# GpSimd's input products of a Mamba scan: four of 512 columns with a signal each, in place of two of 1024

## The chip, the cores and the metric

One core of a Trainium2 chip. The metric is the device time of one launch, in microseconds. One program runs a whole two-layer network on 1024 tokens of width 256.

## What is computed

The network is attention, a sparsified feed-forward layer, a Mamba layer and a mixture of experts, each followed by a residual sum and a layer norm. The change lies in the Mamba layer. Cut to what matters:

```python
dt = softplus(dt_low @ dt_proj_w.T + dt_proj_b)     # (T, 512)
A = -exp(A_log)                                     # (512, 16)
def step(h, inp):                                   # over the 1024 tokens
    x_t, dt_t, B_t, C_t = inp
    dA  = exp(dt_t[:, :, None] * A[None])
    dBx = dt_t[:, :, None] * B_t[:, None, :] * x_t[:, :, None]
    h = h * dA + dBx
    y = einsum('bdn,bn->bd', h, C_t)
```

There are 512 channels and 16 states per channel. The changed instructions make dBx.

## The kernel before, in words

The channels lie on partitions in KI = 4 blocks k of 128, the tokens in NH = 2 halves h of TH = 512 columns. The scan goes over i = 0 to 31: half h = i // 16, state n = i % 16. For each i:

- **SyncE (SP)** spreads row n of B over the partitions (`spread_b`, L537 to L544, into one of two buffers) and row n of C (`spread_c`, L554). The load of B for i waits until the products of i - 2 are made (L543).
- **GpSimd (POOL)** makes dBx = dtx * B in `state_input(i)` (L636 to L645): two instructions, blocks 0 and 1 and then blocks 2 and 3, 128x1024 each (L643), where dtx = dt * x was made before (`times_x`, L632). Each signals `dBx_ready` once. dBx has two buffers, so from i = 2 on a product waits for the scans of i - 2 that read the same blocks (L642). Then `times_c(i)` (L653, 128x512) multiplies block 0 of the new state by C, once the first scan of i is done.
- **ScalarE (ACT)** makes dA of block k in PSUM (L1330), two buffers, each waiting for the scan of two blocks earlier; it also copies C to PSUM (L1290).
- **VectorE (DVE)** runs four scans (L1707, 128x512), each with dA from PSUM and dBx from SBUF, and one product of blocks 1 to 3 with C (L1720, 128x1536, one operand in PSUM).
- **TensorE (PE)** adds the four products to y in PSUM by matmuls with the identity (`accumulate`, L985).

The order on every queue is written by hand. On POOL it is: `times_x(0)`, `state_input(0)`, `inverse_deviation(1, 1)` (L612, then a memset), and then for i = 0 to 31 `state_input(i + 1)` followed by `times_c(i)`; `times_x(1)` comes after i = 14 and a small `inverse_deviation` after i = 22. So the products are made one state ahead of their scans.

Other work is threaded between the scans. These pieces of VectorE are named below:

- ahead of the first scan, `statistics(1, 1)`, whose last instruction is L1512 (128x4), and after the scans of i = 0 `normalise(1, 1)`, four L1518 (128x256, SBUF to SBUF); TensorE transposes their results, ScalarE copies them (`features(1, 1)`), and TensorE then computes the second half's projections (`late_x`, L888) and convolutions (`late_conv`, L925, i = 1 to 4);
- `late_softplus` in i = 10 to 13, after the second scan: L1625 and L1627, 128x512, both operands in SBUF;
- `gate_y(0)` after i = 16: L1679 (an operand in PSUM) and L1685 (both in SBUF), four of each in turn. TensorE's first matmul of i = 16 waits for the last L1679;
- `statistics(2, 0)` and `normalise(2, 0)` (L1512 and L1518 again) after i = 21 and i = 24.

ScalarE takes logarithms for the second half in i = 13 (`softplus_ln`, L1283, with a table load before and one after it), ahead of the dA of i = 14.

Of the kernel before, what the change touches and what calls it, by code (L numbers as in the profile page):

```python
# [23 lines left out]
ALU = mybir.AluOpType  # L24
# [3 lines left out]
P = 128  # L28
T = 1024
NT = T // P  # L30
TH = 512
# [18 lines left out]
KI = DI // P  # L50
NS = 16
# [90 lines left out]
def out_bank(tt):  # L142

    return 0 if tt < TPH else 4 + tt % 2
# [16 lines left out]
def build(nc, a, out, scratch, bc_rows, x_rows, results):  # L161
    ctx = ExitStack()
    with ctx:
# [3 lines left out]
        def sem(name):  # L167
            return ctx.enter_context(nc.semaphore(name))
# [24 lines left out]
        def take(words):  # L193
            lo = at[0]
            at[0] += words
            assert at[0] <= ARENA, at[0]
            return arena[:, lo:lo + words]
# [101 lines left out]
        dtx = take(KI * T).rearrange("p (k t) -> p k t", k=KI)  # L299
# [3 lines left out]
        dBx = take(2 * KI * TH).rearrange("p (b k t) -> p b k t", b=2, k=KI)  # L303
# [4 lines left out]
        b_of = lambda i: early_b[:, i % 2, :] if i < NS else b_sb[:, i % 2, :]  # L308
# [114 lines left out]
        dBx_ready = sem("dBx_ready")  # L423
        scanned = sem("scanned")
# [55 lines left out]
        def _(sp):  # L480
# [56 lines left out]
            def spread_b(i):  # L537

                h, n = divmod(i, NS)
                if n == 0:  # L540
                    sp.wait_ge(rows_out[h], DMA)
                if i >= 2:
                    sp.wait_ge(dBx_ready, 2 * (i - 1))  # L543
                sp.dma_start(b_of(i), bc_rows[h, n:n + 1, :].broadcast_to([P, TH])).then_inc(b_loaded[i % 2], DMA)  # L544

            def spread_c(i):
# [8 lines left out]

            write_rows(0)
            spread_b(0)
            spread_b(1)
            spread_c(1)
            sp.wait_ge(down_ready, NT)  # L560
# [32 lines left out]
        def _(pool):  # L593
# [42 lines left out]
            def state_input(i):  # L636

                h, n = divmod(i, NS)
                pool.wait_ge(b_loaded[i % 2], (i // 2 + 1) * DMA)
                for k in (0, 2):  # L640
                    if i >= 2:
                        pool.wait_ge(scanned, KI * (i - 2) + k + 2)  # L642
                    nc.gpsimd.tensor_tensor(dBx[:, i % 2, k:k + 2, :], dtx[:, k:k + 2, h * TH:(h + 1) * TH],  # L643
                                            b_of(i).unsqueeze(1).broadcast_to([P, 2, TH]),
                                            ALU.mult).then_inc(dBx_ready, 1)  # L645

            def times_c(i):

# [767 lines left out]
        def _(dve):  # L1416
# [47 lines left out]
            for n, entry in enumerate(MAX):  # L1464
                phase = entry[0]
                h, g = PHASES[phase]
# [35 lines left out]
            def add_residual(source, layer, tt):  # L1502
                nc.vector.tensor_tensor(y_tok[:, tt, :], source, x_tok[:, tt, :], ALU.add).then_inc(y_ready, 1)
                tile_statistics(layer, tt)

            def statistics(layer, h):

                dve.wait_ge(tile_stats, layer * NT + (h + 1) * TPH)
                for tt in range(h * TPH, (h + 1) * TPH):
                    last = nc.vector.bn_aggr(mv[:, tt, :], stats[:, tt, :])  # L1510
                link(last)
                nc.vector.tensor_scalar(mv[:, h * TPH:(h + 1) * TPH, 1], mv[:, h * TPH:(h + 1) * TPH, 1], EPS, None,  # L1512
                                        ALU.add).then_inc(stats_ready, 1)

            def normalise(layer, h):
                dve.wait_ge(rstd_ready, layer * NH + h + 1)
                for tt in range(h * TPH, (h + 1) * TPH):
                    nc.vector.tensor_scalar(x_tok[:, tt, :], y_tok[:, tt, :], mv[:, tt, 0:1], rstd[:, tt:tt + 1],  # L1518
                                            ALU.subtract, ALU.mult).then_inc(norm_ready, 1)
# [101 lines left out]
            def late_softplus(k):  # L1621

                t = slice(TH, T)
                dve.wait_ge(sp_w_ready, KI + k + 1)
                link(nc.vector.scalar_tensor_tensor(out=late_e[k % 2], in0=late_w[:, k, :], scalar=-1.0, in1=late_e[k % 2],  # L1625
                                                    op0=ALU.add, op1=ALU.subtract))
                nc.vector.tensor_tensor(dt_[:, k, t], dt_[:, k, t], late_e[k % 2], ALU.subtract).then_inc(sp_d_used, 1)  # L1627

            def late_dt():
                dve.wait_ge(sp_d_used, KI)  # L1630
                for k in range(KI):
                    dve.wait_ge(sp_ln, KI + k + 1)
                    nc.vector.tensor_tensor(dt_[:, k, TH:T], dt_[:, k, TH:T], late_w[:, k, :], ALU.add).then_inc(dt_done, 1)
# [34 lines left out]
            def gate_y(h):  # L1668

                t = slice(h * TH, (h + 1) * TH)  # L1670
                dve.wait_ge(dBx_ready, 2 * (h + 1) * NS)
                for k in range(KI + 1):
                    if k < KI:
                        if h:
                            dve.wait_ge(y_last, k + 1)
                        elif k == 0:
                            dve.wait_ge(y_acc, NS)
                            dve.wait_ge(y_acc_pool, NS)
                        nc.vector.scalar_tensor_tensor(out=dtx[:, k, t], in0=xa[:, k, t], scalar=cc("skip", k),  # L1679
                                                       in1=ps[:, 4 + k, :], op0=ALU.mult, op1=ALU.add).then_inc(y_part, 1)  # L1680
                    if h and k == 1:
                        dve.wait_ge(gates_ready, 1)
                    if k:
                        dve.wait_ge(y_part, h * KI + k)
                        nc.vector.tensor_tensor(dtx[:, k - 1, t], dtx[:, k - 1, t], sz[:, k - 1, t], ALU.mult).then_inc(ym_ready, 1)  # L1685
# [4 lines left out]
            def subtract_maximum(h):  # L1690
                tts = slice(h * TPH, (h + 1) * TPH)
                logits = ps[:, 6 if h else 0, 0:NT * E].rearrange("p (t e) -> p t e", t=NT)[:, tts, :]
                dve.wait_ge(logit_ready, h + 1)
                link(nc.vector.tensor_reduce(r_max[:, tts], logits, AX.X, ALU.max))
                nc.vector.tensor_tensor(r_p[:, tts, :], logits, r_max[:, tts].unsqueeze(2).broadcast_to([P, TPH, E]),
                                        ALU.subtract).then_inc(r_sub, 1)

            for i in range(NH * NS):
                h, n = divmod(i, NS)
                if i >= 2:  # L1700
                    dve.wait_ge(pmul_done, i - 1)
                    dve.wait_ge(h_kept, min(i - 1, NS))
                for k in range(KI):
                    if k % 2 == 0:
                        dve.wait_ge(dBx_ready, 2 * i + k // 2 + 1)
                    dve.wait_ge(dA_ready, KI * i + k + 1)
                    nc.vector.tensor_tensor_scan(hs[:, i % 2, k, :], ps[:, 2 + k % 2, :], dBx[:, i % 2, k, :],  # L1707
                                                 h_last[:, k, n:n + 1] if h else 0.0, ALU.mult, ALU.add).then_inc(scanned, 1)
                    if k == 1 and 0 <= i - 10 < KI:
                        late_softplus(i - 10)  # L1710
                    if k == 1 and i == NS - 2:
                        late_dt()
                if i == 0:
                    normalise(1, 1)
                dve.wait_ge(scanned, KI * (i + 1))
                dve.wait_ge(c_ready, i + 1)
                if i >= 2:
                    dve.wait_ge(y_acc, i - 1)
                if i < NH * NS - 1:
                    nc.vector.tensor_tensor(hc[:, i % 2, 1:KI, :], hs[:, i % 2, 1:KI, :],  # L1720
                                            ps[:, 1, :].unsqueeze(1).broadcast_to([P, KI - 1, TH]), ALU.mult).then_inc(cmul_done, 1)
                else:
                    for k in range(1, KI):
                        nc.vector.tensor_tensor(hc[:, i % 2, k, :], hs[:, i % 2, k, :], ps[:, 1, :], ALU.mult).then_inc(cmul_done, 1)
                if i == NS:
                    gate_y(0)
                if i >= NS + 1 and i < NS + 1 + TPH:
                    tt = i - NS - 1
                    dve.wait_ge(mout_ready, tt + 1)
                    add_residual(ps[:, out_bank(tt), 0:D], 2, tt)  # L1730
                if i == NS + 5:
                    statistics(2, 0)
                if i == NS + 8:
                    normalise(2, 0)
                if i == NS + 15:
                    subtract_maximum(0)
            gate_y(NH - 1)
            def choose(h):

# [257 lines left out]
```

## Time and profile before

| | us |
|---|---|
| median of 3 runs (lowest, highest) | 722.88 (722.41, 723.7) |
| profiled execution | 723.47 |
| its span in the trace | 721.7 |
| mean granted TensorE clock in it | 0.925 |

The span runs from the first instruction recorded to the end of the last; 1.8 us of the execution's time lie around it. Engines are PE, PEld (weight loads), DVE, ACT, POOL and SP. Busy time is the time in which instructions of an engine are executing. An instruction that cannot go on because something that it needs is held by another counts as busy, for it has begun: the profile shows that as a longer duration, not as idle time. Times in the rows are counted from the start of the span. The scan runs from 311.9 to 561.2 us.

### The profile page before, as it was taken

How to read it: one execution, taken by the hardware profiler on the slowest of the kernel's cores; microseconds unless marked ns; L12 is line 12 of the kernel's file. 1: busy time of each engine (PE TensorE's matmuls, PEld its weight loads, DVE VectorE, ACT ScalarE, POOL GpSimd, SP SyncE). 2: the span in 40 equal slices, each digit the busy share in tenths (PEclk: the TensorE clock that was granted, in tenths of full speed). 3: DMA queues.
4: the chain of work that ended last, by engine and by line, in shares of the span. 5: the costliest groups of instructions: out<-in, count | busy, mean ns of one | idle time of the engine just before them, and what ended most of it. 6: DMA issues, size and time to landing. Idle time of an engine off the chain costs nothing.

```text
span 721.7 us, 8140 instructions
## 1 busy us (share of the span) xinstructions
PE 592.9 (82%) x2534; PEld 313.7 (43%) x2534; DVE 521.3 (72%) x834; ACT 325.7 (45%) x612; POOL 292.8 (41%) x204
## 2 busy tenths in 40 slices
PE   5789999989998989929997776677577999899950
PEld 2455444435543743614432222342133677577740
DVE  1778978844446679788889999999999858233226
ACT  2315576657323134516576565244454442333313
POOL 1000000020200000396887668688886001677634
PEclk9979999999999999868999789798989999999985
DMA  4869200000200000121212113121321493333323
GB/s 157 213 174 268 100 2 3 2 2 1 95 1 0 1 0 5 45 67 59 84 63 91 59 45 109 53 85 60 97 86 36 134 269 115 95 103 100 99 92 135
DMA packets 25824, 57.80 MB, mean 80 GB/s; under 512 B 4179, under 2 KB 10067, under 8 KB 24276
## 3 DMA queue, kind: packets, MB, share of 16 engines
q1 hardware_dynamic: 20919, 46.95, 21.4%
q0 software_dynamic: 3232, 8.23, 3.7%
q10 hardware_dynamic: 1632, 2.10, 1.0%
q8 instruction: 22, 0.36, 0.2%
q14 instruction: 19, 0.16, 0.1%
HBM read 47.73 MB, written 9.44 MB: 79 GB/s over the span
## 4 chain that ended last, share of the span: by engine, by line
PE 45%; DVE 34%; issue 10%; ACT 5%; POOL 3%; DMA 2%; DVEq 0%; POOLq 0%; SPq 0%; ACTq 0%
DVE arena L1707 15%; PE ps L870 6%; PE ps L1126 5%; PE ps L786 5%; DVE arena L1479 4%; PE ps L771 4%; PE ps L1144 4%; PE ps L753 3%; PE ps L880 3%; PE ps L985 2%; PE ps L704 2%; PE ps L1046 1%; DVE x_tok L1518 1%; PE ps L888 1%; POOL arena L643 1%
## 5 line engine op out<-in xcount | busy, mean ns | idle before, releaser
L985 PE MATMUL ps<-arena,ident 128*128 128x512 f32 x256 | 135.5, 671 | 51.8 <-DVE arena L1720 39.0
L643 POOL TENSOR_TENSOR arena<-arena 128x1024 f32<-128x1024 f32 x64 | 151.6, 2388 | 14.9 <-DVE arena L1707 11.5
L1707 DVE TENSOR_TENSOR_SCAN arena<-ps,arena 128x512 f32<-128x512 f32 x128 | 150.2, 1232 | 2.9 <-ACT ps L1330 2.9
L1330 ACT ACTIVATE ps<-arena,cols 128x512 f32<-128x512 f32 x128 | 87.7, 688 | 111.2 <-DVE arena L1707 111.2
L1188 ACT ACTIVATE arena<-ps 128x512 f32<-128x512 f32 (+1 forms) x152 | 81.5, 577 | 65.8 <-PE ps L774 50.3
L985 PEld LDWEIGHTS ps<-arena,ident 128*128 128x128 f32 x256 | 51.8, 212 | 129.5 <-issue 56.7
L1479 DVE TENSOR_REDUCE arena<-ps 128x1 f32<-128x512 f32 (+3 forms) x152 | 91.1, 655 | 15.9 <-PE ps L756 8.6
L599 POOL DMA_DIRECT2D arena<-arena x8 | 4.7, 582 | 147.3 <-DVE arena L1474 147.3
L753 PE MATMUL ps<-arena 96*128 96x512 bf16 (+3 forms) x192 | 59.4, 346 | 4.6 <-DVE arena L1479 4.3
L870 PE MATMUL ps<-x_feat,arena 128*128 128x512 f32 x128 | 56.6, 594 | 3.2 <-DVE arena L1579 1.9
L1720 DVE TENSOR_TENSOR arena<-arena,ps 128x1536 f32<-128x1536 f32 x31 | 54.4, 1754 | 4.9 <-PE ps L985 4.0
L771 PE MATMUL ps<-arena 99*128 99x512 bf16 (+3 forms) x192 | 56.7, 330 | 1.1 <-DVE arena L1447 0.9
L653 POOL TENSOR_TENSOR arena<-arena 128x512 f32<-128x512 f32 x32 | 37.8, 1182 | 39.5 <-DVE arena L1707 35.3
L612 POOL TENSOR_TENSOR rstd<-mv,minus_half 128x4 f32<-128x4 f32 x8 | 8.5, 1067 | 105.8 <-DVE mv L1512 105.6
L677 POOL DMA_INDIRECT arena<-x_rows,arena x31 | 30.1, 970 | 42.7 <-DVE arena L1824 33.5
L1126 PE MATMUL ps<-arena 128*128 x124 | 43.5, 474 | 0.4 <-ACT arena L1389 0.4
L1896 DVE TENSOR_TENSOR arena<-arena,ps 128x176 f32<-128x176 f32 x31 | 10.5, 338 | 46.0 <-ACT arena L1396 46.0
L786 PE MATMUL ps<-arena 128*32 128x512 f32 (+3 forms) x384 | 41.6, 507 | 0.0
L888 PE MATMUL ps<-x_feat,arena 128*128 128x512 f32 x64 | 32.7, 661 | 6.6 <-ACT arena L1246 2.6
L684 POOL DMA_INDIRECT results<-arena x31 | 30.5, 984 | 18.0 <-DVE arena L1903 11.0
L870 PEld LDWEIGHTS ps<-x_feat,arena 128*128 128x128 f32 x128 | 24.0, 190 | 30.7 <-issue 29.0
L753 PEld LDWEIGHTS ps<-arena 96*128 96x128 bf16 x192 | 19.0, 100 | 42.1 <-DVE arena L1479 33.1
(201 smaller groups left out, 956.7 us busy)
## 6 DMA issues: line engine op xcount, KB each, us to landing
arena<-bc_rows SPq DMA_DIRECT2D x64, 256.0 KB, 3.3
arena<-in_w_gu SPq DMA_DIRECT2D x4, 1408.0 KB
scratch<-arena SPq DMA_DIRECT2D x8, 384.0 KB, 3.4
arena<-scratch SPq DMA_DIRECT2D x16, 192.0 KB, 4.2
arena<-in_w_dn SPq DMA_DIRECT2D x4, 704.0 KB
arena<-scratch SPq DMA_DIRECT2D x16, 128.0 KB, 4.1
arena<-results SPq DMA_DIRECT2D x4, 512.0 KB, 5.1
x_feat<-in_x_feat ACTq DMA_DIRECT2D x4, 256.0 KB, 5.8
```

The costliest lines, as they stand in the source:

```text
L643: nc.gpsimd.tensor_tensor(dBx[:, i % 2, k:k + 2, :], dtx[:, k:k + 2, h * TH:(h + 1) * TH], b_of(i).unsqueeze(1).broadcast_to([P, 2, TH]), ...
L753: mm = nc.tensor.matmul(ps[:, bank, c:c + w], q_st[0:KROWS, h, head, (tt % TPH) * P:(tt % TPH + 1) * P], k_st[0:KROWS, half, head, 0:w], s ...
L771: mm = nc.tensor.matmul(ps[:, RB + n % RB, c:c + w], k_st[0:KX, st // TPH, head, (st % TPH) * P:(st % TPH + 1) * P], q_st[0:KX, h, head, T ...
L786: mm = nc.tensor.matmul(ps[VC * j:VC * (j + 1), 6 + phase % 2, TH - w:TH], v_aug[:, st, G * g + j, :], probs[:, r % 3, j, 0:w], start=(st ...
L870: mm = nc.tensor.matmul(ps[:, bank, :], w[:, k, b, :], x_feat[:, k, h * TH:(h + 1) * TH], start=(k == 0), stop=(k == KD - 1))
L985: mm = nc.tensor.matmul(ps[:, 4 + k, :], ident[:, :], hc[:, i % 2, k, :], start=(n == 0), stop=(n == NS - 1))
L1126: mm = nc.tensor.matmul(ps[:, m % 2, 0:2 * EI], slot_xf[:, m % 2, k, :], w_gu[:, bass.ds(expert, 1), k, :], start=(k == 0), stop=(k == KD ...
L1188: nc.scalar.activation(probs[:, r % 3, js[0]:js[-1] + 1, 0:w], ps[:, RB + n % RB, 0:w * len(js)].rearrange("p (j t) -> p j t", t=w), ACT.E ...
L1330: nc.scalar.activation(ps[:, 2 + k % 2, :], dt_[:, k, h * TH:(h + 1) * TH], ACT.Exp, scale=a_neg[:, k, n:n + 1]).then_inc(dA_ready, 1)
L1479: nc.vector.tensor_reduce(nmax[:, half, tt, js[0]:js[-1] + 1], ps[:, n % RB, 0:w * len(js)].rearrange("p (j t) -> p j t", t=w), AX.X, ALU.max,
L1707: nc.vector.tensor_tensor_scan(hs[:, i % 2, k, :], ps[:, 2 + k % 2, :], dBx[:, i % 2, k, :], h_last[:, k, n:n + 1] if h else 0.0, ALU.mult ...
L1720: nc.vector.tensor_tensor(hc[:, i % 2, 1:KI, :], hs[:, i % 2, 1:KI, :], ps[:, 1, :].unsqueeze(1).broadcast_to([P, KI - 1, TH]), ALU.mult). ...
```

## The change

`state_input` makes the four blocks in four instructions of 128x512, each with its own signal, and its wait for an earlier scan is by block. The counts in the other waits on `dBx_ready` follow: SyncE's load of B, `gate_y`, and the scans, each of which now waits for its own block.

```diff
@@ spread_b, on SyncE
                 if i >= 2:
-                    sp.wait_ge(dBx_ready, 2 * (i - 1))
+                    sp.wait_ge(dBx_ready, KI * (i - 1))
@@ state_input, on GpSimd
                 pool.wait_ge(b_loaded[i % 2], (i // 2 + 1) * DMA)
-                for k in (0, 2):
+                for k in range(KI):
                     if i >= 2:
-                        pool.wait_ge(scanned, KI * (i - 2) + k + 2)
-                    nc.gpsimd.tensor_tensor(dBx[:, i % 2, k:k + 2, :], dtx[:, k:k + 2, h * TH:(h + 1) * TH],
-                                            b_of(i).unsqueeze(1).broadcast_to([P, 2, TH]),
-                                            ALU.mult).then_inc(dBx_ready, 1)
+                        pool.wait_ge(scanned, KI * (i - 2) + k + 1)
+                    nc.gpsimd.tensor_tensor(dBx[:, i % 2, k, :], dtx[:, k, h * TH:(h + 1) * TH], b_of(i), ALU.mult).then_inc(dBx_ready, 1)
@@ gate_y, on VectorE
-                dve.wait_ge(dBx_ready, 2 * (h + 1) * NS)
+                dve.wait_ge(dBx_ready, KI * (h + 1) * NS)
@@ the scans, on VectorE
                 for k in range(KI):
-                    if k % 2 == 0:
-                        dve.wait_ge(dBx_ready, 2 * i + k // 2 + 1)
+                    dve.wait_ge(dBx_ready, KI * i + k + 1)
                     dve.wait_ge(dA_ready, KI * i + k + 1)
```

## Rows read from the trace of the kernel before

**Rows 1.** The page, part 1: busy us (share of the span) and instructions
```profile
PE 592.9 (82%) x2534; PEld 313.7 (43%) x2534; DVE 521.3 (72%) x834; ACT 325.7 (45%) x612; POOL 292.8 (41%) x204
```
**Rows 2.** Stretches of the scan: length, busy us by engine, granted clock, DMA share, GB/s
```profile
325.60:330.20 4.60, 4.59 (x6) 2.01 (x7) 3.96 (x4) 3.87 (x8) 2.59 (x2) 0.50 0.04 8
330.20:335.40 5.20, 5.20 (x14) 2.33 (x13) 5.17 (x5) 3.81 (x8) 3.30 (x2) 1.00 0.33 95
345.00:365.00 20.00, 20.00 (x48) 8.86 (x47) 18.30 (x15) 11.22 (x21) 16.92 (x10) 1.00 0.26 79
376.10:388.60 12.50, 11.97 (x26) 4.01 (x24) 12.41 (x10) 9.30 (x18) 10.57 (x6) 1.00 0.27 89
520.90:553.40 32.50, 24.13 (x61) 10.51 (x60) 32.33 (x26) 17.22 (x27) 28.20 (x15) 0.89 0.26 88
```
**Rows 3.** Costliest groups from 305 to 565 us: busy, mean ns, idle before
```profile
L643 POOL TENSOR_TENSOR arena<-arena 128x1024 f32<-128x1024 f32 x64 | 151.6, 2388 | 14.9 <-DVE arena L1707 11.5 <-DMA arena<-bc_rows 2.8 <-issue 0.2
L1707 DVE TENSOR_TENSOR_SCAN arena<-ps,arena 128x512 f32<-128x512 f32 x128 | 150.2, 1232 | 2.9 <-ACT ps L1330 2.9
```
**Rows 4.** Single lines over the whole span: duration ns min/median/max, first and last start
```profile
L1512 DVE TENSOR_SCALAR mv<-mv x8: 170/170/1614, 178.7 to 714.1; 128x4 f32<-128x4 f32 x8
L1518 DVE TENSOR_SCALAR x_tok<-y_tok,mv,rstd x32: 400/408/2427, 180.0 to 716.6; 128x256 f32<-128x256 f32 x32
L1685 DVE TENSOR_TENSOR arena<-arena x8: 676/686/2170, 453.0 to 567.9; 128x512 f32<-128x512 f32 x8
L632 POOL TENSOR_TENSOR arena<-arena x8: 1259/1676/1712, 301.0 to 436.0; 128x512 f32<-128x512 f32 x8
L653 POOL TENSOR_TENSOR arena<-arena x32: 1085/1204/1292, 317.8 to 557.9; 128x512 f32<-128x512 f32 x32
```
**Rows 5.** Timeline around `normalise(1, 1)`: start us, us, engine, line, operation
```profile
309.60 2.34 POOL L643 TENSOR_TENSOR arena<-arena 128x1024 f32<-128x1024 f32 x1
310.35 1.61 DVE L1512 TENSOR_SCALAR mv<-mv 128x4 f32<-128x4 f32 x1
316.35 1.61 DVE L1518 TENSOR_SCALAR x_tok<-y_tok,mv,rstd 128x256 f32<-128x256 f32 x1
317.76 1.14 POOL L653 TENSOR_TENSOR arena<-arena 128x512 f32<-128x512 f32 x1
318.87 2.38 POOL L643 TENSOR_TENSOR arena<-arena 128x1024 f32<-128x1024 f32 x1
318.98 2.43 DVE L1518 TENSOR_SCALAR x_tok<-y_tok,mv,rstd 128x256 f32<-128x256 f32 x1
321.33 2.43 DVE L1518 TENSOR_SCALAR x_tok<-y_tok,mv,rstd 128x256 f32<-128x256 f32 x1
```
**Rows 6.** Timeline of `late_softplus` in i = 10, the first of four alike
```profile
391.14 2.75 POOL L643 TENSOR_TENSOR arena<-arena 128x1024 f32<-128x1024 f32 x1
391.72 2.72 DVE L1627 TENSOR_TENSOR arena<-arena 128x512 f32<-128x512 f32 x1
```
**Rows 7.** Timeline between i = 13 and i = 14: ScalarE's first dA, VectorE's first scan
```profile
426.55 1.30 ACT L1330 ACTIVATE ps<-arena,cols 128x512 f32<-128x512 f32 x2
427.99 1.22 DVE L1707 TENSOR_TENSOR_SCAN arena<-ps,arena 128x512 f32<-128x512 f32 x1
```
**Rows 8.** Timeline of `gate_y(0)`
```profile
451.71 2.35 POOL L643 TENSOR_TENSOR arena<-arena 128x1024 f32<-128x1024 f32 x1 [2.76 <-DMA arena<-bc_rows]
453.00 1.60 DVE L1685 TENSOR_TENSOR arena<-arena 128x512 f32<-128x512 f32 x1
454.01 2.79 POOL L643 TENSOR_TENSOR arena<-arena 128x1024 f32<-128x1024 f32 x1
455.18 2.17 DVE L1685 TENSOR_TENSOR arena<-arena 128x512 f32<-128x512 f32 x1
```
**Rows 9.** Timeline at the start of `normalise(2, 0)`
```profile
513.96 2.36 POOL L643 TENSOR_TENSOR arena<-arena 128x1024 f32<-128x1024 f32 x1
515.56 0.91 DVE L1518 TENSOR_SCALAR x_tok<-y_tok,mv,rstd 128x256 f32<-128x256 f32 x1
```

## The prediction

> **What bounds the kernel now.** I read the page's busy shares first, then the scan in stretches, then the groups, then durations line by line, then single instructions of VectorE and GpSimd side by side. TensorE is busy for 82% of the span and VectorE for 72% [rows 1], but that is a mean over stages. In the scan, TensorE is the bound up to about i = 6: there it is busy for 20.00 of 20 us and VectorE for 18.30 [rows 2]. After that VectorE is: 12.41 of 12.50 us, and 32.33 of 32.50, which is five states at 6.50 us each [rows 2]. GpSimd, whose instructions change, is never the bound: in those five states it is busy for 28.20 of 32.50 us and idles 0.86 us in each [rows 2]. The scans waited 2.9 us in all, for ScalarE and never for GpSimd [rows 3]. So an earlier signal per block, taken by itself, buys nothing.
>
> What matters is in the durations. L1512 takes 0.17 us, L1518 0.41 and L1685 0.68 in the median, but up to 1.61, 2.43 and 2.17 [rows 4]. The long ones stand beside a GpSimd product and end with it. L1512 begins at 310.35 and ends at 311.96; the product beside it ends at 311.94. The third L1518 ends at 321.41, 0.16 behind the product that ends at 321.25; it had begun at 318.98, as soon as the 1.14 us product with C ahead of it had ended at 318.90 [rows 5]. L1627 ends at 394.44, 0.55 behind a product that ends at 393.89 [rows 6], and the first two L1685 do likewise, at 454.60 behind 454.06 and at 457.35 behind 456.80 [rows 8]. VectorE's operations on SBUF operands alone cannot run beside a GpSimd product: they wait for the one that has begun and then go ahead of the next, though that one is already queued (the product of 454.01 loses 0.44 us to L1685) [rows 8]. Each such operation thus pays the rest of ONE product, and the change halves the product.
>
> **How long a half product takes.** No row shows it. Below, half of 2.35 us, 1.18; the shortest GpSimd product of 512 columns took 1.09. Above, L632, which reads the same kinds of operands, takes 1.26 when undisturbed, and L653 at most 1.29 [rows 4, 5]. I take 1.26, from the nearest row. Consecutive products overlap by 0.04 (2.34 long, and 309.60 to the next end), so four are spaced by 1.22 and end 4.92 us after the first begins, against 4.66 for two.
>
> [...]
>
> **The change part by part.** First, `normalise(1, 1)`. The products of i = 0 begin at 307.30, 2.30 ahead of the second [rows 5]. With four, the third ends at 307.30 + 2 x 1.22 + 1.26 = 311.00, and L1512, issued at 310.35, ends at 311.02: 0.94 us earlier. The scans follow, so the first L1518 is issued at 316.35 - 0.94 = 315.41. GpSimd begins i = 1 at 313.16 plus 0.28 = 313.44 (0.28: its four products end later by so much; 313.16 is 318.87 less the pair's 4.60 and L653's 1.11); its products end at 314.70, 315.92, 317.14 and 318.36, and L653 at 319.46. The four L1518 end 0.15 behind one each: 316.07, 317.29, 318.51, 319.61. Before, the last ended at 323.76 [rows 5]. Gain 4.14 us. TensorE's transposes, ScalarE's copy and the projections hang on it, and TensorE is the bound behind them, so all of it is on the path.
>
> Second, TensorE's clock. It restarted its dense work at 325.6 at the lower level (granted 0.50, 1.2 GHz) and was granted full speed (2.4 GHz) at 330.2, 4.6 us on [rows 2]. If that lag holds, nothing is lost; if the rise stays where it is, 4.1 us more run at half speed, 2.1 us lost. I take 0.3, near the first end, because the rise followed the restart.
>
> Third, `late_softplus`, four times. L1625 holds GpSimd up by 0.40 (2.75 against 2.35), so the first half product ends at 391.14 + 1.26 + 0.40 = 392.80 and L1627 0.55 later, 393.35, against 394.44: 1.09 us [rows 6]. At i = 13 the cover ends. ScalarE's first dA of i = 14 comes behind its logarithms and a table load and ends about 427.24 (426.55 and half of 1.30, with their overlap), and the scan of 427.99 would be wanted at 426.90 [rows 7]; it starts at about 427.34, so 0.65 of 1.09 is kept. Sum: 3 x 1.09 + 0.65 = 3.92 us. `late_dt` in i = 14 meets L632, which stays as it is.
>
> Fourth, `gate_y(0)`. Half products end at 452.97 and 454.19. The first L1685, issued at 453.00, is just behind the first boundary and ends at 454.74, 0.14 later than before. The third half product, held 0.44 by it, ends at 455.85, and the second L1685 at 456.40 instead of 457.35. Gain 0.95 us [rows 8], for VectorE and, through the fourth L1679 behind it, for TensorE, which waits for that one.
>
> Fifth, what gets worse. A VectorE step that waits for the END of the products of a state ends 0.26 to 0.3 later. The first L1518 of `normalise(2, 0)`, issued 1.60 us into a product and ended 0.15 behind it, is one [rows 9], the L1512 of i = 21 another: 0.55 us in all. The product with C queues behind four instructions instead of two, 0.26 later, but GpSimd idles 0.86 us a state [rows 2]. SyncE's load of B waits for all four, 0.26 later, for a state that comes one state on. The 64 new waits on VectorE cost nothing: half of the 128 scans carry one now, and none idles for GpSimd [rows 3]; nor do those on GpSimd (0.2 us of issue over 64) [rows 3].
>
> Sum: 4.14 - 0.3 + 3.92 + 0.95 - 0.55 = 8.2 us, off the profiled 723.47: 715.3. The median of the runs is 0.6 lower: 714.7. With half products of 1.18 us the first part is 4.68, the third 3 x 1.17 + 0.65 = 4.16, the fourth 1.15 and the fifth nothing: 9.7 us, 713.2.
>
> **The rivals.** (a) Less, by the place of the boundaries. A VectorE step pays up to one half product more or less by where it is issued; the first L1685 misses a boundary by 0.03 us. If the first L1518 misses one too (1.22 less), `gate_y` gives nothing (0.95 less) and the clock's rise stays put (1.8 less), 4.2 us are left: 718.7.
>
> (b) No change. A half product could be followed by its twin before VectorE is let in, so that VectorE waits for both as now. Then the waits stay and GpSimd's end is later: 722.9 plus the 0.55 of the fifth part, 723.4. The turn that L1518 and L1685 take between queued products speaks against it [rows 5, 8]; for it, only that half products have not been seen in such a queue.
>
> (c) Slower: GpSimd becomes the bound. A state costs it four spacings and some 1.15 us for the product with C, against 6.50 us. At 1.22 that is 6.03. At 1.50 it is 7.15: 0.65 more in each of 14 states from i = 17 on, 0.90 in three of the first half (12.50 / 2 = 6.25) and 0.48 in five at TensorE's pace (48 matmuls in 20 us, 16 to a state: 6.67), 14.2 us in all, less the 8.2: 728.9 [rows 2]. It decides from a spacing of 1.43 on. L632 took up to 1.71 us [rows 4], but while VectorE's own operations held it up; 1.29 is the most that L653 took.
>
> **How the numbers follow.** A measurement of this kernel can tell about 0.2%, 1.4 us, from no change. I give the forecast 0.66, (a) 0.21, (b) 0.07, (c) 0.06. Faster by over 0.2%: forecast and (a), 0.87. Same: 0.07. Slower: 0.06. The range takes in plain halving with a lucky boundary in `gate_y` (713.2 less 1.2) and (a): 711.8 to 719.2, and leaves out (b) and (c).
>
> **What would show it.** Right: 128x512 products at L643, 128 of them, near 1.26 us; L1627 near 1.6 instead of 2.72; no L1518 above 1.3 and the four ended near 319.6; L1512 near 0.7; the five late states still at 6.50. Wrong: L1627 still above 2.5 (then b), GpSimd without idle time before L653 and scans that wait for it (then c), or the four L1518 short but the projections no earlier.

## The result, and the profile after

The changed kernel takes 715.21 us (median of 4 runs, 714.72 to 716.22) against 722.64 (4 runs, 722.25 to 723.7): a ratio of 0.9897, 95% interval 0.9880 to 0.9914, so 7.4 us faster. The forecast was 714.7 in 711.8 to 719.2. The profiled execution is 714.72 us, its span 712.9, against 721.7.

The groups from 305 to 560 us answer to [rows 3] (L1704 is the scan's line now):

```profile
L643 POOL TENSOR_TENSOR arena<-arena 128x512 f32<-128x512 f32 x128 | 163.6, 1309 | 3.5 <-DMA arena<-bc_rows 3.0
L1704 DVE TENSOR_TENSOR_SCAN arena<-ps,arena 128x512 f32<-128x512 f32 x128 | 150.3, 1232 | 3.3 <-ACT ps L1328 3.2
```

GpSimd does 12.0 us more work (163.6 against 151.6), and the scans still never wait for it. The durations of single lines (minimum, median, maximum; L1510, L1516 and L1683 are the former L1512, L1518 and L1685, and L1625 the former L1627):

```profile
L643 POOL TENSOR_TENSOR arena<-arena x128: 1254/1270/1718, 306.7 to 541.4; 128x512 f32<-128x512 f32 x128
L1510 DVE TENSOR_SCALAR mv<-mv x8: 169/170/730, 178.1 to 705.4; 128x4 f32<-128x4 f32 x8
L1516 DVE TENSOR_SCALAR x_tok<-y_tok,mv,rstd x32: 402/407/1351, 179.4 to 707.9; 128x256 f32<-128x256 f32 x32
L1625 DVE TENSOR_TENSOR arena<-arena x4: 1633/1639/1640, 387.3 to 413.6; 128x512 f32<-128x512 f32 x4
L1683 DVE TENSOR_TENSOR arena<-arena x8: 681/888/1749, 444.6 to 559.6; 128x512 f32<-128x512 f32 x8
```

The medians of L1510 and L1516 are what they were [rows 4]; their maxima fell from 1614 to 730 and from 2427 to 1351 ns. Only operations that met a product changed their length. Most are shorter, but L1683's median rose from 686 to 888 ns, because more of them met a product (see `gate_y(0)` below). A half product, one of 512 columns, takes 1.27 us.

The timeline around `normalise(1, 1)`, against [rows 5]:

```profile
309.13 1.26 POOL L643 TENSOR_TENSOR arena<-arena 128x512 f32<-128x512 f32 x1
309.73 0.69 DVE L1510 TENSOR_SCALAR mv<-mv 128x4 f32<-128x4 f32 x1
313.91 1.27 POOL L643 TENSOR_TENSOR arena<-arena 128x512 f32<-128x512 f32 x1
314.81 0.52 DVE L1516 TENSOR_SCALAR x_tok<-y_tok,mv,rstd 128x256 f32<-128x256 f32 x1
315.13 1.32 POOL L643 TENSOR_TENSOR arena<-arena 128x512 f32<-128x512 f32 x1
315.25 1.35 DVE L1516 TENSOR_SCALAR x_tok<-y_tok,mv,rstd 128x256 f32<-128x256 f32 x1
316.41 1.31 POOL L643 TENSOR_TENSOR arena<-arena 128x512 f32<-128x512 f32 x1
316.52 1.35 DVE L1516 TENSOR_SCALAR x_tok<-y_tok,mv,rstd 128x256 f32<-128x256 f32 x1
317.68 1.14 POOL L651 TENSOR_TENSOR arena<-arena 128x512 f32<-128x512 f32 x1
317.79 1.18 DVE L1516 TENSOR_SCALAR x_tok<-y_tok,mv,rstd 128x256 f32<-128x256 f32 x1
```

Each of the four L1516 ends 0.15 us behind one GpSimd product (the last one behind the product with C, L651): 315.33 behind 315.18, 316.60 behind 316.45, 317.87 behind 317.72, 318.97 behind 318.82. L1510 ends at 310.42, 0.03 behind its product.

Where the 8.8 us between the two profiled spans lie, from the starts of the scans in the two timelines (for instance 388.66 before and 384.22 after for i = 10):

| stretch | before | after | gained | forecast |
|---|---|---|---|---|
| first product to first scan of i = 1 | 18.94 | 14.78 | 4.16 | 4.14 |
| i = 1 to 3 (TensorE's clock) | 13.99 | 14.33 | -0.34 | -0.3 |
| i = 10 to 14 (`late_softplus`) | 39.33 | 35.32 | 4.01 | 3.92 |
| i = 16 to 18 (`gate_y(0)`) | 21.73 | 21.40 | 0.33 | 0.95 |
| i = 21 to 22 and 24 to 25 | 15.56 | 16.05 | -0.49 | -0.55 |

They sum to 7.67 us; all other stretches between scans are equal to 0.01. The remaining 1.1 us lie ahead of the first product (0.6) and behind the scan (0.5), where nothing was changed.

### The profile page after: what moved, and what is told of

Same layout as the page of the kernel before. It is cut to its first block, busy times and chain, and to the rows that moved or that the text cites. A ratio compares the mean times of both kernels' runs of the same rounds, so it can differ in the third digit from the quotient of the medians.

```text
span 712.9 us, 8268 instructions
## 1 busy us (share of the span) xinstructions
PE 592.8 (83%) x2534; PEld 313.5 (44%) x2534; DVE 513.4 (72%) x834; ACT 325.7 (46%) x612; POOL 304.1 (43%) x268
## 4 chain that ended last, share of the span: by engine, by line
PE 45%; DVE 34%; issue 9%; ACT 6%; POOL 2%; DMA 2%; DVEq 0%; POOLq 0%; SPq 0%; ACTq 0%
DVE arena L1704 16%; PE ps L868 6%; PE ps L1124 5%; PE ps L784 5%; DVE arena L1477 4%; PE ps L769 4%; PE ps L1142 4%; PE ps L751 3%; PE ps L878 3%; ACT ps L1328 2%; PE ps L702 2%; PE ps L1044 2%; PE ps L886 1%; DVE arena L1717 1%; DVE arena L1594 1%
## 5 line engine op out<-in xcount | busy, mean ns | idle before, releaser
L643 POOL TENSOR_TENSOR arena<-arena 128x512 f32<-128x512 f32 x128 | 163.6, 1309 | 3.5 <-DMA arena<-bc_rows 3.0
L1704 DVE TENSOR_TENSOR_SCAN arena<-ps,arena 128x512 f32<-128x512 f32 x128 | 150.3, 1232 | 3.3 <-ACT ps L1328 3.2
L651 POOL TENSOR_TENSOR arena<-arena 128x512 f32<-128x512 f32 x32 | 37.9, 1183 | 31.9 <-DVE arena L1704 27.1
```

The source lines that it names most:

```text
L643: nc.gpsimd.tensor_tensor(dBx[:, i % 2, k, :], dtx[:, k, h * TH:(h + 1) * TH], b_of(i), ALU.mult).then_inc(dBx_ready, 1)
```

## The experiments

Each line below gives the medians of the kernel and of the kernel before on the same chip, and the ratio with its 95% interval.

**1. Split, but wait by pairs.** Is it the length of a product or the finer signals?

```diff
-                        pool.wait_ge(scanned, KI * (i - 2) + k + 1)
+                        pool.wait_ge(scanned, KI * (i - 2) + k // 2 * 2 + 2)
...
-                    dve.wait_ge(dBx_ready, KI * i + k + 1)
+                    if k % 2 == 0:
+                        dve.wait_ge(dBx_ready, KI * i + k + 2)
```

> All products are split into four of 512 columns, but every wait on them and every wait of theirs is by pairs of blocks, as before. Theory (VectorE's operations on SBUF alone pay the rest of one GpSimd product, and only the product's length counts): 715.2 us, as the changed kernel, L1625-like steps of late_softplus near 1.64 us. Rival (the finer signals let scans and products start earlier): most of the 7.4 us is lost again, 721 to 723.

713.97 us against 723.76, ratio 0.9886 (0.9859 to 0.9912): the whole gain without one finer wait. L1625 takes 1.64 us as in the changed kernel, and each stretch between scans is within 0.1 us of it. So the rival, that the finer signals give the gain, is out.

**2 to 4. Which products?** A set SPLIT_STATES says for which i the products are split; the others are made in pairs. Counts of `dBx_ready` come from a table.

```diff
-                for k in (0, 2):
+                for k in range(KI) if i in SPLIT_STATES else ():
+                    if i >= 2:
+                        pool.wait_ge(scanned, KI * (i - 2) + k + 1)
+                    nc.gpsimd.tensor_tensor(dBx[:, i % 2, k, :], dtx[:, k, h * TH:(h + 1) * TH], b_of(i), ALU.mult).then_inc(dBx_ready, 1)
+                for k in () if i in SPLIT_STATES else (0, 2):
```

> Only the products of i = 0, 1 and 2 are split, those that run beside L1512 and normalise(1, 1). Theory: the first part of the sum and the clock's term, 4.14 - 0.3 = 3.8 us faster than the kernel before, 718.8. Rival of the finer signals, whose gain would go by the number of split states (3 of 32): 722.0.

719.96 against 723.76, ratio 0.9947 (0.9926 to 0.9967): 3.8 us, as the theory said. In its trace the way from the first product to the first scan of i = 1 is 14.78 us, as in the changed kernel.

> Only the products of i = 12 to 15 are split, those that run beside late_softplus in i = 10 to 13. Theory: the third part of the sum, 3.9 us faster than before, 718.7, with the scan of i = 14 waiting for ScalarE. Rival of the finer signals (4 of 32 states): 721.7.

718.87 against 723.76, ratio 0.9933 (0.9913 to 0.9953): 4.9 us, between 3.4 and 6.3, where 3.9 was expected; in its trace i = 10 to 14 takes 35.32 us instead of 39.33, the 4.01 of the changed kernel.

> All other products are split, i = 3 to 11 and 16 to 31, gate_y(0) among what runs beside them. Theory: gate_y(0) gives up to 0.95 us and the two steps that wait for the last product of a state take 0.55 us: 722.6, between 722.0 and 723.0. Rival of the finer signals (25 of 32 states): 716.8.

723.17 against 723.76, ratio 0.9984 (0.9969 to 0.9999). The other 25 states gain 0.6 us by the median (0.1 to 2.2 by the interval), where the rival wanted 5.8. So seven of the 32 states carry nearly all of the gain: those whose products run beside `normalise(1, 1)` and `late_softplus`. In the trace of this kernel `gate_y(0)` gives 0.08 us, and the two steps that wait for the last product of a state cost 0.52 more.

**5. No product beside it at all.** Unsplit products, held back by a wait:

```diff
                 pool.wait_ge(b_loaded[i % 2], (i // 2 + 1) * DMA)
+                if 12 <= i < 12 + KI:
+                    pool.wait_ge(sp_d_used, i - 11)
```

> The kernel before, products unsplit; only the products of i = 12 to 15 are held back until late_softplus of i = 10 to 13 has ended, so that no GpSimd product runs beside it. Theory: L1627 takes its undisturbed time, about 0.69 instead of 2.72 us; three times 2.04 and 0.65 at i = 13, where ScalarE becomes the bound: 6.8 us faster than the kernel before, about 716.2. Rival (L1627 is long by itself, or the splitting acts by its finer signals): no change, 723.

716.69 against 721.82, ratio 0.9899 (0.9828 to 0.9971). That is 5.1 us by the medians. The wide interval (2.1 to 12.4 us) holds the 6.8 that were expected and much else; the trace is sharper. The source view of the line (L1629 there):

```profile
L1629 DVE TENSOR_TENSOR arena<-arena x4: 691/691/692, 392.2 to 415.7; 128x512 f32<-128x512 f32 x4
```

0.69 us, all four, instead of 2.72 [rows 6]; i = 10 to 14 takes 32.48 us instead of 39.33, 6.85 less. So L1627 is not long by itself: three quarters of it was waiting.

**6. Halve once more.** Eight products of 256 columns a state:

```diff
-                    nc.gpsimd.tensor_tensor(dBx[:, i % 2, k, :], dtx[:, k, h * TH:(h + 1) * TH], b_of(i), ALU.mult).then_inc(dBx_ready, 1)
+                    for c in range(0, TH, TH // 2):
+                        nc.gpsimd.tensor_tensor(dBx[:, i % 2, k, c:c + TH // 2], dtx[:, k, h * TH + c:h * TH + c + TH // 2],
+                                                b_of(i)[:, c:c + TH // 2], ALU.mult).then_inc(dBx_ready, 1)
```

> The changed kernel with each product halved once more, eight instructions of 256 columns a state. From spacings of 2.30 for 1024 columns and 1.22 for 512, a fixed part of 0.14 us and 0.54 for 256 columns: 0.68 apart, 5.44 and 1.15 = 6.59 us of GpSimd a state against 6.50. Theory: the waits halve again (2.2 us at normalise, 1.6 at late_softplus, 0.5 at gate_y) and GpSimd becomes the bound by 0.09 us in each late state (2.2 us back): 713, between 711 and 716. Rival (the cost of an instruction on GpSimd is larger for short ones): from a spacing of 0.80 on GpSimd bounds every state by 0.5 us and more, 722 or above.

712.01 against 721.82, ratio 0.9837 (0.9767 to 0.9907). The time is as forecast, but partly by luck. Against the changed kernel the traces give 2.3 us at `normalise(1, 1)` (2.2 expected) and 0.5 at `gate_y(0)` (0.5), but only 0.45 of 1.6 at `late_softplus`; and GpSimd's pace costs the late states nothing, where 2.2 was expected, but 1.7 us are lost at `normalise(2, 0)` instead. The source view of the products, and five late states in a stretch (length, busy us of PE, PEld, DVE, ACT, POOL, granted clock):

```profile
L644 POOL TENSOR_TENSOR arena<-arena x256: 712/722/1210, 305.6 to 540.3; 128x256 f32<-128x256 f32 x128
```

```profile
512.90:545.40 32.50, 24.24 (x60) 10.52 (x60) 32.33 (x27) 17.22 (x27) 29.15 (x40) 0.90 0.19 60
```

A product of 256 columns takes 0.72 us, more than half of 1.27, so a fixed part is there; but the late states still run at 6.51 us and GpSimd is not yet the bound. It is late enough, though, that `normalise(2, 0)` meets the middle of its row instead of the last product, and i = 24 to 25 takes 10.22 us (8.50 in the changed kernel). The timeline there:

```profile
502.56 2.76 POOL L644 TENSOR_TENSOR arena<-arena 128x256 f32<-128x256 f32 x4
502.65 2.82 DVE L1518 TENSOR_SCALAR x_tok<-y_tok,mv,rstd 128x256 f32<-128x256 f32 x1
```

VectorE did not get its turn behind the product that was running: four of them passed, to 505.32, and L1518 ended 0.15 behind the last. At `normalise(1, 1)` of the same kernel the four L1518 took 0.95, 0.81, 0.81 and 0.81 us: the first was issued 0.12 us before a boundary (where one product ends and the next may begin) and came in at the next one, the others came in behind the product that was running. At `late_softplus` the first of the four L1627 took 2.15 us and the others 1.10: it let the product that was running pass, and then the product with C too. That is the missing 1.1 us of that term.

**7 and 8. Hold instead of wait, with and without the split.** The hold of experiment 5, and two more: blocks 2 and 3 of i = 1 until `normalise(1, 1)` is done, the products of i = 18 until `gate_y(0)` is. In the unsplit kernel the same lines stand before and in its loop over (0, 2).

```diff
+                if i == NS + 2:
+                    pool.wait_ge(ym_ready, KI)
                 for k in range(KI):
+                    if i == 1 and k == 2:
+                        pool.wait_ge(norm_ready, 2 * NT)
```

> The changed kernel, and products held back where VectorE has work on SBUF alone: blocks 2 and 3 of i = 1 until normalise(1, 1) has ended, those of i = 12 to 15 until late_softplus, those of i = 18 until gate_y(0). Theory: 2.6 us off normalise, 3 x 0.95 off late_softplus (nothing more at i = 13, where ScalarE is the bound), 2.0 off gate_y: 7.4 us faster than the changed kernel, about 707.8. Rival (GpSimd, held back, becomes late for the scans behind): no gain on the changed kernel, 715.

706.43 against 721.82, ratio 0.9757 (0.9688 to 0.9827). Its timeline at `normalise(1, 1)` (L1522 and L649 there):

```profile
314.70 1.35 DVE L1522 TENSOR_SCALAR x_tok<-y_tok,mv,rstd 128x256 f32<-128x256 f32 x4
315.97 1.74 DVE L1723 TENSOR_TENSOR arena<-arena,ps 128x1536 f32<-128x1536 f32 x1
316.13 2.50 POOL L649 TENSOR_TENSOR arena<-arena 128x512 f32<-128x512 f32 x2 [2.13 <-DVE x_tok L1522]
```

All four take 1.35 us together (4.16 in the changed kernel, 7.40 before). GpSimd idles 2.13 us for it. VectorE never waits for GpSimd later, and TensorE does so for 0.8 us in the whole scan (0.7 in the changed kernel). From the first product to the first scan of i = 31 this kernel gains 7.45 us on the changed one, where 7.4 was expected.

> The kernel before, products unsplit, with the same three holds. Theory: with nothing left to wait for, the length of a product no longer matters: 0.6 us more than the split kernel at normalise and L1512, 0.5 less at the two later steps that wait for the last product: about 708, the same as with the split. Rival (the split is worth something of its own): several us slower than the split kernel with holds.

707.83 against 721.82, ratio 0.9783 (0.9713 to 0.9853): the intervals of the two lie over each other. In the traces the way from the first product to the first scan of i = 31 takes 233.98 us with the split and 233.13 without it (249.10 in the kernel before, 241.43 in the changed one); 0.5 us of that difference lies at the two steps that wait for the last product of a state. Another 0.3 lies at `normalise(1, 1)`, where the split was expected to be 0.6 ahead; but these two executions are not alike there. In that of experiment 7 TensorE's granted clock was 0.50 (1.2 GHz) from 304.7 to 308.1, its L884 took 5.41 us instead of 3.72, and the last step of `statistics(1, 1)` was issued 4.73 us after the first product and not 3.05. It ended 4.96 us after it, in the changed kernel 3.74. With these 1.2 us off the 233.98, an estimate, the split would be ahead by some 0.4. Once VectorE's steps meet no product, the split that was worth 7.4 us is thus worth next to nothing.

**9 and 10. Where the row of B lands.** `gate_y(0)` gave 0.33 and not 0.95 us. In the changed kernel's profile the products of i = 18 started 7.34 us after the first scan of i = 16, in that of before 6.53, and in experiments 2, 3 and 5, with unsplit products at i = 18, the scan of i = 17 came 14.54, 15.03 and 14.54 us after that of i = 16, not 13.96. They wait for a row of B that is loaded behind the shared experts' weights. So the profile of the kernel before had the earliest landing and the shortest way, 13.96 us, of these four with unsplit products at i = 18, and a gain of 0.33 us read against it says little; three with split products there (the changed kernel, experiments 1 and 4) lie at 14.06 to 14.35.

```diff
             for i in range(2, NH * NS):
+                spread_b(i)
                 if i == NS + 2:
                     sp.wait_ge(dt_done, NH * KI)
...
-                spread_b(i)
                 spread_c(i)
```

> The changed kernel with one move on SyncE: in i = 18 the row of B is loaded ahead of the shared experts' weights and not behind them. Theory (what gate_y(0) costs is set by when that row lands, and so by which products of i = 18 run beside it): the products of i = 18 start about 3.8 us after the first scan of i = 16 instead of 7.3, only the first L1685 meets one, and the scan of i = 17 starts 12.5 us after that of i = 16 instead of 14.1: 1.6 to 2 us faster than the changed kernel. Rival (the row's place does not matter): 14.1 us and no difference.

714.71 against 723.09, ratio 0.9888 (0.9859 to 0.9916). By the medians that is 8.4 us where the changed kernel gained 7.4, and the two intervals lie over each other, so the times do not tell. In the trace the products start 4.30 us after the scan of i = 16 (3.8 expected) and the scan of i = 17 comes at 12.85 instead of 14.10: 1.25 us less, not 1.6. Its timeline at the first L1683:

```profile
445.08 1.98 DVE L1683 TENSOR_TENSOR arena<-arena 128x512 f32<-128x512 f32 x1
445.22 1.29 POOL L643 TENSOR_TENSOR arena<-arena 128x512 f32<-128x512 f32 x1
```

It ended 0.55 behind that product, which began 0.14 us after it: it had missed the boundary just ahead.

The profiled span is 713.5 us all the same, against 712.9 in the changed kernel. 1.3 us of it lie behind the scan, where the experts begin: the granted clock was at the lower level (1.2 GHz) for 6.8 us instead of 3.4. The stretches of the changed kernel and of this one:

```profile
609.40:612.80 3.40, 3.40 (x9) 1.98 (x8) 0.34 (x1) 0.70 (x2) 2.48 (x4) 0.50 0.33 102
606.50:613.30 6.80, 6.30 (x14) 3.75 (x15) 0.34 (x1) 1.43 (x4) 4.97 (x7) 0.50 0.35 101
```

It is 3.4 us in nine of the twelve profiles and 6.8 in those of experiments 7, 8 and 9. Why it is longer there was not tested.

> The kernel before with the same move on SyncE. Theory: the same first scan of i = 17, about 12.2 us after that of i = 16 instead of 14.0 to 15.0, so that unsplit products cost gate_y(0) no more than split ones: 2 to 3 us faster than the kernel before. Rival: no difference.

722.46 against 723.09, ratio 0.9993 (0.9975 to 1.0010): the timed runs show no gain. Its profile does, the scan of i = 17 at 11.99 us and the span 718.8 against 721.7, of which 2.5 lie here. The mechanism within the stretch stands, and here the unsplit products cost `gate_y(0)` 0.86 us less than the split ones. What it is worth in the total is left open by the two medians (0.6 us, up to 1.8 by the interval). Two things that vary from one execution to the next may cover it, though neither was tested: the landing of the row, and the start of the first product, which lies anywhere from 304.95 to 309.41 us in the twelve profiles of this study, by code that no kernel here changes.

## Why the prediction was right, point by point

- **VectorE pays the rest of one product.** Shown: L1627 at 2.72, 1.64 and 0.69 us with whole, half and no products beside it, and experiment 8, where the length all but stops to matter. A mere slowing of two engines that run at once would not make each step end 0.15 or 0.55 us behind a product. That the earlier signal is worth nothing is shown by experiment 1.
- **The half product.** Taken as 1.26, measured 1.27. The 128 of them cost 12.0 us more busy time than the 64 whole ones, which GpSimd's idle time hid (in five late states it was busy for 28.20 us before [rows 2] and 29.51 after). The Trainium skill (GPSIMD Engine Reference, section on performance versus the Vector engine) puts a `tensor_tensor` on this engine at about 2.6 cycles an element at 1.2 GHz, which makes, as an estimate, 0.55 us for every 256 columns. The traces agree: 0.72 us for 256 columns, 1.27 for 512 and 2.35 for 1024 lie 0.55 and 1.08 apart. By the same three durations each product costs 0.17 to 0.19 us beyond that, and 64 more products make 11 to 12 us. The product with C does not fit in every second state, where its 512 columns take 1.09 us; why is not known.
- **`normalise(1, 1)`** 4.16 for 4.14: each of the four ended behind the very product that the working named, the last behind the product with C.
- **TensorE's clock** 0.34 for 0.3:

```profile
320.90:326.10 5.20, 5.20 (x7) 2.12 (x8) 4.61 (x5) 4.19 (x8) 5.20 (x5) 0.50 0.17 62
326.10:330.70 4.60, 4.60 (x12) 2.09 (x11) 4.51 (x4) 3.13 (x7) 3.81 (x4) 1.00 0.34 115
```

  The granted clock (the third figure from the end) rose to the upper level (2.4 GHz) 5.2 us after TensorE's restart at 320.9, against 4.6 before [rows 2]. Other executions say the same: i = 1 to 3 takes 14.33 to 14.36 us in experiments 1, 2 and 9, which have the split there, and 13.97 to 14.22 in experiments 3, 4, 5 and 10, which have not. That the rise would follow the restart was right; that it would follow it by 0.6 us more was a guess that came out.
- **`late_softplus`** 4.01 for 3.92. The L1625 below ends 0.55 us behind the half product beside it. ScalarE did become the bound at i = 14, as the bracket on the scan says; i = 13 gained 0.73 us (9.92 to 9.19), not 1.09:

```profile
386.66 1.71 POOL L643 TENSOR_TENSOR arena<-arena 128x512 f32<-128x512 f32 x1
387.28 1.64 DVE L1625 TENSOR_TENSOR arena<-arena 128x512 f32<-128x512 f32 x1
418.72 1.30 ACT L1328 ACTIVATE ps<-arena,cols 128x512 f32<-128x512 f32 x2
419.54 1.22 DVE L1704 TENSOR_TENSOR_SCAN arena<-ps,arena 128x512 f32<-128x512 f32 x1 [0.28 <-ACT ps L1328]
```

- **`gate_y(0)`** is the term that was mis-sized: 0.33 for 0.95. The step took the landing of the row of B as fixed relative to the scans; it came 0.81 us later, and all four L1683 met a product, where two L1685 had before. The working followed only the first two. By its own figures the fourth half product runs from 455.81 to 457.51, and the third L1685, issued at 456.98, would have ended 0.40 us later than undisturbed, which leaves 0.55 of the 0.95. The timeline after:

```profile
444.07 1.26 POOL L643 TENSOR_TENSOR arena<-arena 128x512 f32<-128x512 f32 x1 [3.00 <-DMA arena<-bc_rows]
444.56 1.33 DVE L1683 TENSOR_TENSOR arena<-arena 128x512 f32<-128x512 f32 x1
446.47 1.09 DVE L1683 TENSOR_TENSOR arena<-arena 128x512 f32<-128x512 f32 x1
448.14 1.09 DVE L1683 TENSOR_TENSOR arena<-arena 128x512 f32<-128x512 f32 x1
449.16 1.75 DVE L1683 TENSOR_TENSOR arena<-arena 128x512 f32<-128x512 f32 x1
```

  Up to the scan of i = 17 VectorE lost 0.14 us; the 0.47 us that it won from there to i = 18 are the gain, since TensorE, released by the fourth L1677 (the former L1679), no longer kept L1501 (L1503) waiting. The line before:

```profile
466.11 0.42 DVE L1503 TENSOR_TENSOR y_tok<-ps,x_tok 128x256 f32<-128x256 f32 x1 [0.39 <-PE ps L999]
```

  But experiments 2, 5 and 10, unsplit there, take the same 7.29 us from the scan of i = 17 to that of i = 18 as the changed kernel's 7.30 (7.77 before), so it is not shown that the split won them.
- **What gets worse** 0.49 for 0.55, at the two places named.
- The rivals: (a) came in part, at `gate_y`. (b) was seen in the changed kernel nowhere, but at two steps with products of 256 columns. (c) was not met even by eight products a state, with the late states at 6.51 us.

## What to carry to other kernels

Look at an operation's longest durations beside its median: a step that is sometimes four times its usual length, and then always ends just behind an instruction of another engine, is likely waiting where the profile shows it as busy. Experiment 5 is the test: take the other engine's instruction away and see whether the step is short. If two engines exclude each other by whole instructions, the length of the hidden engine's instructions is a cost on the visible one; halving them halves the wait, but keeping them out of the way costs a semaphore wait at each place and, here, gave twice as much (14.0 us without the split, experiment 8; 15.4 with it, at 706.4 us the fastest version of this study). It needs an engine with idle time to spend, as GpSimd had. Splitting pays only where the two meet, so price it place by place and not by the number of instructions.

## What the hardware showed that was not expected

With GpSimd products of 256 columns queued back to back, VectorE did not always come in behind the product that was running. In experiment 6 one L1518 waited while four went through (2.82 us), and one L1627 let the running product and the 512 columns of the product with C pass (2.15 us instead of 1.10). With products of 512 and 1024 columns every waiting step but one came in at the next boundary. The one is the L1683 of experiment 9, issued 0.21 us before a product's end. The shortest such time at which a step came in, with the next product queued, is 0.37 us (the first L1516 of `normalise(1, 1)` above). One case does not make a limit, and the L1627 was issued 0.55 us ahead of the boundary that it missed. What decides it was not found.

Three VectorE operations show the exclusion: `tensor_tensor` with both inputs in SBUF (0.69 us to 2.72), `tensor_scalar` from SBUF to SBUF (0.40 to 2.43) and even its 128x4 form (0.17 to 1.61). The scans and L1720, with one tensor in PSUM, do not: 1.19 to 1.28 us for a scan and 1.74 to 1.76 for L1720 in every profile, beside products or not.
